# Rows of tokens scattered to their expert tiles in DRAM and loaded plainly, in place of a gather for each tile

**Trace summary.** The page is one execution under the profiler, slowest core; times in us unless marked ns, Lnnn a source line. Parts: engine busy times, 40 slices in busy tenths (PEclk is TensorE's granted clock), DMA queues, the critical chain, the costliest instruction groups (busy, mean ns, idle before and its releaser), DMA issues. The chain is left out here.

```text
span 2904.5 us, 52878 instructions
## 1 busy us (share of the span) xinstructions
PE 2560.4 (88%) x15633; PEld 1309.7 (45%) x15633; DVE 2035.9 (70%) x3105; ACT 1660.0 (57%) x3397; POOL 422.1 (15%) x652
## 2 busy tenths in 40 slices
PE   6788884999999999959499999967999999999766
PEld 2588872433333333349244444423433333333366
DVE  5544445788888888353378888856788888887253
ACT  4222211377777787815237667650677777887624
POOL 1322202000000000027311111112000000000045
PEclk9888876699999999969669999985899999999868
DMA  1000002010110110025311111102101110110135
GB/s 43 1 1 0 0 0 80 15 30 16 29 29 19 26 29 22 1 67 172 113 31 45 40 34 44 36 2 80 30 19 27 29 24 20 29 29 8 41 94 167
DMA packets 52841, 110.53 MB, mean 38 GB/s; under 512 B 10474, under 2 KB 28356, under 8 KB 46596
## 3 DMA queue, kind: packets, MB, share of 16 engines
q1 hardware_dynamic: 44644, 96.92, 12.7%
q0 software_dynamic: 4992, 10.23, 1.1%
q10 hardware_dynamic: 3104, 2.05, 0.3%
HBM read 87.54 MB, written 20.84 MB: 37 GB/s over the span
## 5 line engine op out<-in xcount | busy, mean ns | idle before, releaser
L509 DVE TENSOR_REDUCE Fmaxes<-Fm 128x1 f32<-128x1024 f32 x512 | 603.3, 1219 | 100.6 <-PE Fm L273 99.2
L509 DVE TENSOR_REDUCE Hmaxes<-Hm 128x1 f32<-128x1024 f32 x512 | 603.4, 1220 | 100.5 <-PE Hm L273 99.0
L420 ACT ACTIVATE Fprob<-Fs 128x512 f32<-128x512 f32 x1024 | 528.5, 604 | 118.1 <-PE Fs L285 117.6
L420 ACT ACTIVATE Hprob<-Hs 128x512 f32<-128x512 f32 x1024 | 528.5, 604 | 118.1 <-PE Hs L285 117.5
L285 PE MATMUL Fs<-Fqa,Fka 64*128 64x512 f32 x1024 | 409.1, 466 | 5.9 <-ACT Fprob L420 5.2
L285 PE MATMUL Hs<-Hqa,Hka 64*128 64x512 f32 x1024 | 409.1, 466 | 5.6 <-ACT Hprob L420 5.1
L905 ACT ACTIVATE Lprob<-Ls 128x512 f32<-128x512 f32 (+3 forms) x640 | 301.7, 542 | 127.3 <-PE Ls L786 126.2
L273 PE MATMUL Hm<-Hka,Hqa 64*128 64x512 f32 x1024 | 350.6, 460 | 19.7 <-DMA Hka<-H_kparts 16.0
L273 PE MATMUL Fm<-Fka,Fqa 64*128 64x512 f32 x1024 | 350.4, 460 | 19.6 <-DMA Fka<-F_kparts 16.0
L273 PEld LDWEIGHTS Hm<-Hka,Hqa 64*128 64x128 f32 x1024 | 162.3, 195 | 277.2 <-DVE Hmaxes L509 253.0
L273 PEld LDWEIGHTS Fm<-Fka,Fqa 64*128 64x128 f32 x1024 | 162.2, 195 | 276.9 <-DVE Fmaxes L509 252.7
(11 more groups left out here) (564 smaller groups left out, 2841.5 us busy)
## 6 DMA issues: line engine op xcount, KB each, us to landing
FEw<-in_L_ffn_W SPq DMA_DIRECT2D x39, 256.0 KB
HEw<-in_L_ffn_W SPq DMA_DIRECT2D x39, 256.0 KB, 2.8
Fqa<-F_qparts SPq DMA_DIRECT2D x64, 128.0 KB
Fka<-F_kparts SPq DMA_DIRECT2D x64, 128.0 KB
Lqa<-L_qparts SPq DMA_DIRECT2D x64, 128.0 KB
Lka<-L_kparts SPq DMA_DIRECT2D x64, 128.0 KB
Hqa<-H_qparts SPq DMA_DIRECT2D x64, 128.0 KB
Hka<-H_kparts SPq DMA_DIRECT2D x64, 128.0 KB
```

The lines of the kernel that those rows point to most:

```text
L420: nc.scalar.activation(prob[:, kt % PSLOTS, q0:q1], seat(kt, n)[:, 0:q1 - q0], ACT.Exp, scale=SCALE).then_inc(expd, 1)
L509: nc.vector.reduce_max(maxes[:, qt, half:half + 1], mps[j % 2][:, 0:width], AX.X)\
```

**Timings so far.**

| what | value |
|---|---|
| time, median of 3 runs | 2903.14 us (2898.95 to 2904.09) |
| profiled execution, its own time | 2906.76 us |
| span of the profile | 2904.5 us |
| TensorE (PE) busy | 2560.4 us, 88% |
| VectorE (DVE) busy | 2035.9 us, 70% |
| ScalarE (ACT) busy | 1660.0 us, 57% |
| GpSimd (POOL) busy | 422.1 us, 15% |
| granted TensorE clock, mean | 0.896 |

**Task.**

```python
m = _layernorm(x, ln2_g, ln2_b)
xt = m.reshape(-1, Dd)
probs = jax.nn.softmax(xt @ Wg, axis=-1)
wts, idx = jax.lax.top_k(probs, K)
wts = wts / jnp.sum(wts, axis=-1, keepdims=True)
h1 = jax.nn.gelu(jnp.einsum('td,edf->etf', xt, W1) + b1[:, None, :])
ye = jnp.einsum('etf,efd->etd', h1, W2) + b2[:, None, :]
sel = ye[idx, jnp.arange(T)[:, None], :]
moe_out = jnp.sum(wts[..., None] * sel, axis=1).reshape(Bb, Ss, Dd)
return x + moe_out
```

**Modification.** The plain store of `m` and the 39 gathers go. In their place a DRAM buffer with a row for every row of the 39 tiles is filled with zeros (one transfer, 39 x 64 KB), GpSimd scatters the 32 blocks of 128 token rows (16 blocks, each for the first and for the second choice) to the rows given by `posi`, and SyncE loads the tiles in six plain transfers of 2, 5, 8, 8, 8 and 8 tiles. The loads are issued after the weights of the first four tiles, and wait for all 32 scatters. `rows` keeps only what the scatters of the results need.

```diff
-    m_d = nc.dram_tensor(name + "_tokens", (T, C), F32, kind="Internal").ap()
+    x_d = nc.dram_tensor(name + "_dealt", (TILES * P, C), F32, kind="Internal").ap()
...
+        dealt_at = lambda s, n: 16 * (turn_no * (TOP * NT // KEEP) + n)
+        PARTS_X = [0, 2, 7, 15, 23, 31, TILES]
+        x_in = [sem(f"part_in{i}") for i in range(len(PARTS_X) - 1)]
+        zeros = sb("zeros", [P, C])
...
-                sp.wait_ge(normed, NT)
-                sp.dma_start(m_d.rearrange("(t p) c -> p t c", p=P), m[:, :, :]).then_inc(kept, 16)
                 sp.wait_ge(filled, FILLED)
+                sp.dma_start(x_d.rearrange("(k p) c -> p k c", p=P), zeros[:, :].unsqueeze(1).broadcast_to([P, TILES, C]))\
+                    .then_inc(kept, 16)
...
                 for k in range(TILES):
+                    if k == KEEP:
+                        for s in range(KEEP):
+                            sp.wait_ge(dealt[s], dealt_at(s, TOP * NT // KEEP))
+                        for g in range(len(x_in)):
+                            lo, hi = PARTS_X[g], PARTS_X[g + 1]
+                            sp.dma_start(xs[:, lo:hi, :], x_d[lo * P:hi * P, :].rearrange("(k p) c -> p k c", p=P))\
+                                .then_inc(x_in[g], 16)
...
-                def gather(k):
-                    s = k % KEEP
-                    if k >= KEEP:
-                        pool.wait_ge(x_in[s], moved_at(s, k // KEEP))
-                    nc.gpsimd.indirect_dma_start(xs[:, k, :], None, m_d[:, :],
-                                                 bass.IndirectOffsetOnAxis(rows[:, 1, k:k + 1].bitcast(U32), 0))\
-                        .then_inc(x_in[s], 16)
+                def deal(n):
+                    s = n % KEEP
+                    if n >= KEEP:
+                        pool.wait_ge(dealt[s], dealt_at(s, n // KEEP))
+                    nc.gpsimd.indirect_dma_start(x_d[:, :],
+                                                 bass.IndirectOffsetOnAxis(posi[:, 0, n:n + 1].bitcast(U32), 0),
+                                                 m[:, n % NT, :], None).then_inc(dealt[s], 16)
...
                 pool.wait_ge(kept, 16)
-                pool.wait_ge(step, at["tokens"])
-                for k in range(TILES):
-                    gather(k)
+                pool.wait_ge(normed, NT)
+                pool.wait_ge(step, at["posi"])
+                for n in range(TOP * NT):
+                    deal(n)
+                pool.wait_ge(step, at["rows"])
                 for k in range(TILES):
                     scatter(k)
...
                 def turn(k):
-                    s = k % KEEP
-                    pe.wait_ge(x_in[s], moved_at(s, k // KEEP + 1))
+                    pe.wait_ge(x_in[sum(k >= lo for lo in PARTS_X[1:])], 16)
...
-                need("rows")
-                nc.vector.tensor_scalar(rows[:, 1, :], rows[:, 0, :], T - 1, None, ALU.bitwise_and).then_inc(step, 1)
```

More of the change, by code:

```diff
@@ L1238, in experts_sorted @@
         ownint = sb("ownint", [P, 2, TILES], I32)
-        rows = sb("rows", [P, 2, TILES], I32)
+        rows = sb("rows", [P, 1, TILES], I32)
         wtab = sb("wtab", [P, TILES])
@@ L1266, in experts_sorted @@
         w1_in = [sem(f"w1_in{i}") for i in range(KEEP)]
-        x_in, y_out = moves["x_in"], moves["y_out"]
+        dealt, y_out = moves["x_in"], moves["y_out"]
         moved_at = lambda s, n: 16 * (turn_no * len(range(s, TILES, KEEP)) + n)
+        dealt_at = lambda s, n: 16 * (turn_no * (TOP * NT // KEEP) + n)
+        PARTS_X = [0, 2, 7, 15, 23, 31, TILES]
+        x_in = [sem(f"part_in{i}") for i in range(len(PARTS_X) - 1)]
+        zeros = sb("zeros", [P, C])
         back_in = [sem(f"back_in{i}") for i in range(NB)]
@@ L1274, in experts_sorted @@
                      + [("rank", q) for q in range(NB)]
-                     + ["empty", "rows", "tokens", "before", "owner", "own", "own512", "s2", "r2", "wj", "whigh", "wlow",
+                     + ["empty", "rows", "before", "owner", "own", "own512", "s2", "r2", "wj", "whigh", "wlow",
                         "pair1", "pair2", "weigh0", "wts", "owned", "spread", "b1s", "wtab0", "wtab"])
         at = {n: k + 1 for k, n in enumerate(DVE_STEPS)}
-        FILLED = 5
+        FILLED = 6
         with nc.Block() as block:
@@ L1305, in _ @@
             def _(pool):
+                nc.gpsimd.memset(zeros[:, :], 0.0).then_inc(filled, 1)
                 nc.gpsimd.memset(ones[:, :], 1.0).then_inc(filled, 1)
@@ L1308, in _ @@
                 nc.gpsimd.memset(b2s[:, :, :, :], 0.0).then_inc(filled, 1)
-                pool.wait_ge(filled, 3)
+                pool.wait_ge(filled, 4)
                 nc.gpsimd.memset(keep[:, :, 0:1], 0.0).then_inc(filled, 1)
                 nc.gpsimd.tensor_tensor(x[:, :, :], x[:, :, :], n1[:, :, :], ALU.add).then_inc(filled, 1)
-                def gather(k):
-                    s = k % KEEP
-                    if k >= KEEP:
-                        pool.wait_ge(x_in[s], moved_at(s, k // KEEP))
-                    nc.gpsimd.indirect_dma_start(xs[:, k, :], None, m_d[:, :],
-                                                 bass.IndirectOffsetOnAxis(rows[:, 1, k:k + 1].bitcast(U32), 0))\
-                        .then_inc(x_in[s], 16)
+                def deal(n):
[5 more added lines that the diff above has]
+                                                 m[:, n % NT, :], None).then_inc(dealt[s], 16)
                 def scatter(k):
```

**Predicted.** TensorE bounds the kernel elsewhere, but here a chain of routing, rows, tiles, scatters and loads sets the time, twice. Each stage adds 15.4 + 2 + 1 - 2.4 = 16 us; 2903.1 + 32 = 2935 us, range 2923 to 2945.

**Outcome.** The kernel now needs 1.2% more time.

| kernel | us, median | lowest to highest | runs |
|---|---|---|---|
| before | 2902.75 | 2895.67 to 2904.17 | 6 |
| changed | 2937.83 | 2935.74 to 2939.36 | 6 |

The ratio is 1.0125, with a 95% interval of 1.0112 to 1.0138: the change costs 35 us. The profiled execution has a span of 2938.1 us, against 2904.5 us before. Nearly all of it lies in each experts stage between the moment when VectorE has the positions and the first tile.

The account below looks back on a forecast made before the run.

Parts of the forecast that it names:

- the gap before the first tile: Between positions ready and first transpose in each stage: waiting for all 32 scatters delays the first transpose by 15.4 us.
- restart and queueing: At the tiles: TensorE restarts at granted clock 0.52, about 2 us; weight loads from the fifth tile queue behind rows, 1 us.
- The estimate of 2 us: In GpSimd's scatters of token rows: 2 us added to 41 us for the large VectorE operations beside them.
- The step from the last scatter's end to the load's issue: Between scatters and plain loads: 1.4 us, taken from the kernel before, moving 2816 to 2817.4.
- the first load: Before the first transpose: the first plain load, 128 KB, should take 2.3 us to its first reader.
- The tail: At each stage's end: output scatters no longer come after 39 gathers and follow their tile at once, minus 2.4 us.
- Off the path: Around the routing and scatters: the zero fill and the dropped store lie off the path; no time counted.
- The other side: Before the tiles: scatters at half cost have rows there when bias matmuls end, leaving the shorter tail, 2898 us; faster 0.03.

**Why the prediction was right, and which of its terms were not.**

The forecast was 2935 us, and the measured time is 2937.83 us; the direction, the mechanism and the size held. That it came within 3 us is in part luck: two of its terms were off in opposite directions, the gap before the first tile by 2.5 and 3.8 us too little in the two stages, restart and queueing by 2.8 us too much in each. With only one of the two put right the forecast would have been 2941 or 2930 us, still inside its range of 2923 to 2945 us.

**The main cause.** Before, each tile waited for its own gather (one indirect transfer that brings a tile's 128 rows); the first tiles' gathers were done while TensorE still had other work, and the later ones ran while tiles were computed. Now every tile waits for the last of 32 scatters, since any of them may hold one of its rows, and TensorE stands idle for 17.55 us before the first tile of the second stage. The proof is a run with the same zero fill, scatters and loads in which the scatters wrote another buffer and the loads did not wait for them: it took 2892.4 us against the changed kernel's 2937.8 us and 2902.8 us for the kernel before. The length of the wait is the number of scatters times GpSimd's pace: with 24 in place of 32 the kernel took 2914.4 us, and the stretch from the positions to the first tile shrank by 9.0 and 10.2 us.

**The gap before the first tile: forecast 15.4 us, measured 17.9 us in the second stage and 19.2 us in the first.** The prediction took the scatters for 43 us (32 at the pace of the old result scatters and 2 us for VectorE beside them) and had them begin 0.4 us after the positions. They took 45.1 us in the second stage and 46.2 us in the first, and began after 0.8 and 0.9 us. The estimate of 2 us is the term that failed: the mean was 1113 ns in the second stage, against 958 ns for the result scatters, which is 32 x 0.155 = 5.0 us. In the kernel before, the gathers lost about 1.5 us in all beside VectorE's operations (the slowest took 2.01 us where most took 0.94 us), but they began only after the large operations that build `tile`, `pair` and `rank`. The change moved the scatters onto these as well. With the scatters held until `rank` was done, the first four took 0.96 to 1.02 us in place of 1.16 to 2.11 us. The kernel as a whole was 7.5 us slower by it, for they began about 8 us later in each stage. The step from the last scatter's end to the load's issue (1.4 us) came as forecast, and so did the first load (2.2 us to its first reader, forecast 2.3 us).

**Restart and queueing: forecast 2 + 1 us, measured 0.2 us.** The clock granted to TensorE (1.00 is full speed) was indeed back at 0.50 in the gap of the second stage, and the first 16 matmuls of the tiles, 8 for each of the first two, took 3.75 us there in place of 2.02 us. The stretch from first transpose to last scaled tile still grew only from 78.0 to 78.2 us. The forecast took the clock from a row but had no row for its 2 us, nor for the 1 us. Behind the first tile's matmuls stands ScalarE's table load (1.28 us), which does not wait for the second tile's; these ran beside it. It began 3.0 us after the first transpose before and 3.2 us after it now, since two effects nearly cancelled: the first tile's matmuls were slower, but before, they had begun about 0.7 us later, behind VectorE's last additions of the biases, which now had long been done. In a run in which matmuls that nobody reads kept TensorE busy until its tiles began, the table load came after 2.5 us and the whole stretch was 77.5 us: the low clock is worth 0.7 us a stage. Nor did the weights queue visibly behind the 2.5 MB of rows: the tiles soon ran at 1.9 us each, as before.

**The tail: forecast -2.4 us, measured -2.0 and -2.1 us.** The scatters of the tiles' results no longer stand behind 39 gathers in GpSimd's queue, and follow their tiles. The last one still began 0.55 us after its tile was scaled and not at once, because the last two tiles are scaled 1 us apart while a scatter takes 1.26 us from start to start.

**Off the path, as forecast.** The zero fill was issued at 2768.26 us, 22 us before the first scatter, and the scatters' first wait ended with VectorE's work on the positions and not with the fill.

**The other side.** The way in which the change could have won needed scatters at half the price, so that the rows were there when TensorE's work before the tiles ended. They cost 1113 ns on average in the second stage where the result scatters before had 969 ns, more and not less.

**What to carry to other kernels.**

A gather for each tile lets the first tile start after one transfer; a scatter into all the tiles is a barrier, and its price is the number of scatters times the pace of the engine that issues them, less what can be hidden before. Count issue time and not bytes: taking the gathers out of GpSimd's queue saved 2 us at the tail of each stage, and waiting for all scatters cost 18 to 19 us at its head. The Trainium skill, page DMA: Bandwidth & Descriptors, section "SWDGE vs HWDGE vs iDMA", puts irregular transfers on GpSimd. These 32 scatters were issued there, most of them 1.26 us apart, with no wait for a transfer between them.

**What the runs showed of the hardware.**

- An indirect scatter of 128 rows of 512 bytes kept GpSimd for 0.96 us and came 1.26 us after the one before it. Beside VectorE operations of 1024 to 1280 elements with both inputs in SBUF it took up to 2.20 us, and one beside `spread` (128x1248, 2.40 us long) took 3.19 us; others beside the same operations took 0.96 us. Beside additions of 128x512 that read one input from PSUM (L1598) all took 0.96 us.
- The granted clock at the same point of the program was not the same in every profiled execution: the last bias matmuls ran at 0.86 us spacing in both stages of the kernel before, and the last four at 0.43 us in both stages of the run whose loads did not wait. There the first tile follows them directly and came 1.6 and 1.7 us earlier. In two other runs the same four ran at 0.43 us in one of the two stages.
- One 128x512 matmul on these fp32 tiles shows as two instructions of 0.43 us at full clock.
- A restart at the 1.2 GHz level after 17.55 us of idle TensorE made the first 16 matmuls 1.7 us longer (3.75 us against 2.02 us), but the stretch from first transpose to last scaled tile only 0.7 us longer (78.2 us against 77.5 us).
